# Block01: the loop over the fourteen middle images written out on all engines

### What does this kernel compute?

```python
h = _layernorm(h + _L0_ffn_ref(h, L0_ffn_weight, L0_ffn_bias), axis=-1)
h = _layernorm(h + _L1_attn_ref(h, L1_attn_Wq, L1_attn_bq, L1_attn_Wk, L1_attn_bk,
                                L1_attn_Wv, L1_attn_bv, L1_attn_Wo), axis=-1)
...
# inside _L1_attn_ref: 16 query heads of 32, 4 key/value heads, causal
attn = jnp.einsum('bikgd,bjkd->bkgij', qg, k) * scale
p = jax.nn.softmax(attn.astype(jnp.float32), axis=-1).astype(dt)
out = jnp.einsum('bkgij,bjkd->bikgd', p, v).reshape(b, t, H * D)
return out @ Wo
```

### Which lines change?

The hardware loop of seven turns with two segments each becomes a Python loop that writes out the fourteen segments one after the other. As `all_segments` is called by all four compute engines, each gets the straight code. The image number is now a Python integer in every segment, so the semaphore counts are constants instead of register values. The operations, their order on each engine, the buffers and the loop of SyncE's queue stay.

```diff
 def all_segments(eng, plan, h):
     run_segment(Segment(-1, "front", 1), plan, h)
     run_segment(Segment(0, "front", 0), plan, h)
-    with eng.Fori(0, (B - 2) // 2) as i:
-        run_segment(Segment(i * 2 + 1, "all", 1), plan, h)
-        run_segment(Segment(i * 2 + 2, "all", 0), plan, h)
+    for b in range(1, B - 1):
+        run_segment(Segment(b, "all", b % 2), plan, h)
     run_segment(Segment(B - 1, "back", 1), plan, h)
     run_segment(Segment(B, "back", 0), plan, h)
```

### Where does the old version spend its time?

One profiled execution on the slowest core, in us unless ns is written; L12 is line 12 of the kernel. 1 busy time (PEld: TensorE's weight loads), 2 busy tenths in 40 slices (PEclk: granted clock), 3 DMA queues, 4 the chain that ended last, 5 costly groups with the idle time before them and its releaser, 6 DMA issues. The chain is left out here.

```text
span 3697.6 us, 60641 instructions
## 1 busy us (share of the span) xinstructions
PE 3033.5 (82%) x18926; PEld 2602.2 (70%) x18926; DVE 2507.4 (68%) x6815; ACT 1572.4 (43%) x4548; POOL 957.2 (26%) x1195
## 2 busy tenths in 40 slices
PE   4768999999999999999958888889865798888830
PEld 4667888888888888888837777777753577777720
DVE  9975666666666666666657777777745556666635
ACT  5533333333333333334336555555544234444412
POOL 0002333333333333222212221222110612222235
PEclk9999999999999999999969898999987899999965
DMA  2220000000000000000010000000011014455435
GB/s 84 74 98 20 18 18 17 17 17 17 17 17 9 11 17 17 17 17 17 12 55 13 23 23 12 23 23 23 12 64 68 18 34 155 162 178 176 159 120 186
DMA packets 121354, 190.34 MB, mean 51 GB/s; under 512 B 74865, under 2 KB 77554, under 8 KB 115090
## 3 DMA queue, kind: packets, MB, share of 16 engines
q1 hardware_dynamic: 106642, 147.96, 12.1%
q0 software_dynamic: 14592, 41.04, 4.1%
HBM read 131.22 MB, written 57.75 MB: 51 GB/s over the span
## 5 line engine op out<-in xcount | busy, mean ns | idle before, releaser
L833 POOL TENSOR_TENSOR turn<-turn 128x256 f32<-128x256 f32 x272 | 198.6, 730 | 862.3 <-DVE turn L893 862.3
L771 ACT ACTIVATE qh<-turn 128x256 fp32r<-128x256 f32 x240 | 100.4, 418 | 514.0 <-POOL turn L833 511.6
L430 PE MATMUL proj<-xTh,wqh 128*128 128x256 f32 x1024 | 303.7, 297 | 0.0
L432 PE MATMUL proj<-xTh,wql 128*128 128x256 f32 x1024 | 293.8, 287 | 0.0
L431 PE MATMUL proj<-xTl,wqh 128*128 128x256 f32 x1024 | 293.6, 287 | 0.0
L1402 ACT ACTIVATE b_prob<-b_prob,b_mx 128x128 f32<-128x128 f32 (+1 forms) x512 | 227.0, 447 | 51.7 <-DVE b_mx L1580 51.0
L430 PE MATMUL acc<-woh,oTh 128*128 128x512 f32 x512 | 226.0, 441 | 23.6 <-DVE oTl L966 19.5
L800 ACT ACTIVATE prob<-prob,mx 128x128 f32<-128x128 f32 (+1 forms) x512 | 226.2, 445 | 40.0 <-DVE mx L959 40.0
L838 POOL TENSOR_TENSOR ql<-turn,qh 128x256 fp32r<-128x256 f32 x240 | 176.8, 737 | 133.7 <-ACT qh L771 133.7
L1331 PE MATMUL b_oTp<-b_pTh,b_vh 128*128 128x256 f32 (+1 forms) x512 | 162.6, 318 | 58.0 <-DVE b_pTl L1587 57.3
L420 PE MATMUL kps<-vv,s 128*128 128x64 f32 x512 | 136.2, 422 | 87.5 <-DVE s L296 46.1
(11 more groups left out here) (375 smaller groups left out, 10046.9 us busy)
## 6 DMA issues: line engine op xcount, KB each, us to landing
e_wraw<-in_wexp SPq DMA_DIRECT2D x24, 1536.0 KB, 6.6
ys<-e_yb SPq DMA_DIRECT2D x23, 1024.0 KB, 5.3
h<-kout SPq DMA_DIRECT2D x16, 512.0 KB, 3.9
xs<-h SPq DMA_DIRECT2D x32, 256.0 KB, 3.2
res<-h SPq DMA_DIRECT2D x32, 256.0 KB, 3.7
h<-res SPq DMA_DIRECT2D x16, 512.0 KB, 2.8
b_x<-h SPq DMA_DIRECT2D x16, 512.0 KB, 4.1
h<-b_y SPq DMA_DIRECT2D x16, 512.0 KB, 3.1
```

The costliest lines, as they stand in the source:

```text
L430: pe.matmul(out, lhs[0], rhs[0], start=start, stop=False)
L432: return pe.matmul(out, lhs[1], rhs[0], start=False, stop=stop)
L771: act.activation(q[h % 2][0][:, :], products(NKV + h)[0], ACT.Copy).then_inc(rope_hi, 1)
L833: pool.tensor_tensor(a, a, b, ALU.add).then_inc(rope_sum, 1)
```

### What were the times without the change?

| | |
|---|---|
| time, median of 3 runs | 3706.67 us (3703.02 to 3706.78) |
| the profiled execution's own time, its span | 3699.43 us, 3697.6 us |
| granted TensorE clock, mean of the span | 0.936 |
| TensorE matmul (PE) busy | 3033.5 us, 82% |
| VectorE (DVE) busy | 2507.4 us, 68% |
| ScalarE (ACT) busy | 1572.4 us, 43% |
| GpSimd (POOL) busy | 957.2 us, 26% |

### Did it help?

The edit saved 1.3% of the run time.

The kernel with the segments written out took 3657.68 us (median of 6 runs, 3654.85 to 3670.17), against 3706.68 us (median of 6) before. The ratio is 0.9872 with a 95% interval of 0.9855 to 0.9889, a gain of 49 us.

A forecast was written before the change was run, and what follows sets the result against it. It took Block01 to be bound by a cycle of engines over its images, TensorE busiest; 18 us for stops plus 11 us for low clock gave a 29 us gain, so 3678 us, range 3661 to 3693 us.

The forecast's parts named there:

- six stops of TensorE at the loop's jumps back: At the loop's six back edges: TensorE idles 3.0 us longer at each, on the path, 18 us in all.
- VectorE's jump back: Before VectorE's first work of six segments: waits for nothing the profile shows, about 2.7 us each, 16.3 us in all.
- TensorE's extra idle time: Ahead of the first product with v after a jump: 3.77 and 3.62 us against 0.69 us, on the path.
- straight code would be fetched in time: Written-out segments: engines fed as needed; the rival had 28 stops of 2.7 us, about 3754 us; slower by over 0.2%: 0.04.
- the second term: Images behind the stops: low granted clock, about half of 20 us counted as gain, 11 us, as some dips stay.
- The clean image: Image without a jump: 50.3 us against a mean of 53.2 us, so thirteen would save 38 us.
- constant semaphore counts count as nothing: Semaphore counts in all segments: turning them from register values into constants was given no gain.

The follow-up runs named there:

- breaks of 1.83 us: Straight code with one extra VectorE product of 128x1024 floats at the start of six segments, against the looped kernel before: 3680.4 us, ratio 0.9932.

### Why was the prediction too cautious?

The prediction was a gain of 29 us (3678 us, at best 3661): 18 us for six stops of TensorE at the loop's jumps back, and 11 us for the low clock behind them. Measured were 49 us (3706.7 to 3657.7 us), 43 us of them between the two profiled executions. Twelve images in a row (segments 2 to 13) took 638.2 us before and 596.2 us after; the 42 us between them are what is accounted for below.

What held: VectorE's jump back was read rightly as the idle time in front of its first work of an image (tile b_am), 2.55 to 2.82 us six times, and TensorE's extra idle time as lying on the path. I priced the six stops at 18 us; images with a stop at full clock give 2.8 and 3.1 us, 18 us again. That straight code would be fetched in time held as well: in the kernel after, no idle time of VectorE before b_am is put down to issue, and ten of twelve images take 49.4 us. The ground for it was misread, though. TensorE was busy for 64.5 of the 70 us from 1930 to 2000 us, but this is not the straight code in front of the loop: VectorE begins the loop's first image at 1955.57 us.

```profile
1955.57 1.21 DVE L1486 TENSOR_REDUCE b_am<-b_x 128x2 f32<-128x1024 f32 x1
```

The Trainium skill, page Advanced Engine Details and Errata, section Control Flow Timing, gives about 108 ns for a compare-and-branch; the trace shows 2.5 to 2.8 us before VectorE's first work behind one, so what was paid here is not the branch alone. The same page's section ISA Cache says that instructions are cached in blocks of 16 KB, 256 instructions; a miss on the way back would fit such a stop, and no run here shows whether it was one.

What failed is the size of the second term. The prediction took half of 20 us for the low clock, 11 us, on the ground that other waits would keep part of the dips (short stretches of low clock). Two things were wrong in it:

- The clean image was taken as 50.3 us, from an image of 53.2 us less its stop. That image still held a short dip: its granted clock was 0.97. The clean image is 49.4 us. With it, 13 x (53.2 - 49.4) = 49 us was there to be won, not 38. That 49 us is also the gain of the medians is chance: in the profile the first of the thirteen images gained 0.2 us (50.4 to 50.2), as no jump came in it, and dips that stayed took 3 us.
- The dips did not stay. TensorE's time at the low level in twelve images fell from 99 us to 10 us, so nearly all of the term came, 24 us in these twelve instead of 11, some 2 us of them the register counts' own time at full clock.

The row of that image of 53.2 us (length, busy time of each engine, granted clock, DMA share, GB/s):

```profile
2115.37:2168.58 53.21, 45.03 (x340) 37.00 (x341) 39.70 (x136) 30.07 (x103) 12.01 (x11) 0.97 0.06 21
```

The step "constant semaphore counts count as nothing" failed too, and it is tied to the dips. At full clock the counts in registers cost only 0.16 us an image. But a loop of two turns on all engines, with one jump and register counts in twelve segments, took 18 us more than straight code, 8.5 us of them in four images ahead of the jump, two of them at a mean clock of 0.84 and 0.87. I had put all dips down to the jumps, and so had no reason to expect the dips in images without a jump to go as well.

The main cause of the measured 49 us is VectorE's loop, above all its jump back with the low clock that follows it. With VectorE alone in the loop, the twelve segments took 624.8 us against 596.2 us with no loop and 638.2 us with all: 28.6 of 42 us. With the other three in the loop and VectorE straight they took 600.9 us. VectorE's loop brings back its register counts with its jumps, and the two were not run apart; but images with a jump at full clock took 2.8 to 3.1 us more than clean ones, about 18 us for six, and this part is the stop. That a stop alone suffices for the low clock is shown by six artificial pauses of VectorE in the straight code: TensorE idled 2.97 us at each, the clock fell to about 0.5 behind them, and of the 25 us that the twelve images took longer than clean ones, 11.5 us came behind the pauses and not in them. That kernel had no jump and no register counts. The remaining third of the 42 us appears when TensorE loops beside VectorE (644.4 us), as 120 us of low clock in place of 61 us and with the same idle times at the jumps. Two thirds of the added low clock are second dips in an image. They came only in kernels where both TensorE and VectorE had register counts. TensorE's longest usual idle time was 1.49 to 1.51 us there, against 1.31 to 1.44 us in the others (once 1.47 us). Whether that longer idle time is how the counts bring about these dips stays open, as does what decides which image has one.

The Trainium skill, page TensorE: Matmul & The Clock Gate, section HAM oscillation, tells of idle gaps, waits for a DMA of about 3 to 5 us, after which the array's clock is halved again and again. The trace agrees, with a granted clock of 0.50 behind an idle time of 3.77 us. It also shows 0.50 behind breaks of 1.83 us, shorter than the gaps of that section, and falls of the clock in images without any longer break; here the measurement decides.

### What carries over to other kernels?

A hardware loop's jump back cost time here on VectorE, which the others wait for at that moment, and none that shows on TensorE; look for idle time put down to issue in front of the first work of a turn, and write out that engine's loop first. Price a stop of TensorE by the stop and by the slower matmuls behind it: with breaks of 1.83 us the second was twice the first. Don't count semaphore counts in registers as free: at full clock they made an image 0.16 us longer, and up to 4 us longer where dips came with them. For what an image costs without disturbance, take one whose granted clock reads 1.00, and compare kernels of different sessions by their ratio to a common one.

### What did the runs show of the hardware?

- A jump back held VectorE for 2.5 to 2.8 us and TensorE for 2.74 us; on TensorE it was hidden, and the time did not tell one jump from six.
- Breaks of TensorE of 1.83 us and of 2.97 us, six of each, brought about the same time at the low clock level, 44 and 48 us.
- The clock also fell with no longer break than usual: twice in the straight code (10 us in all) and repeatedly with register counts, where two images of the same 344 matmuls took 49.60 us and 53.58 us in a row.
- With both engines' counts in registers TensorE's longest usual idle time was 1.49 to 1.51 us, against 1.31 to 1.33 us in straight code; second dips in an image came only with the former.
- A loop of one turn left no register counts (58953 instructions, against 58941), so it can't be used to test them.
